# Fused four-layer graph network: the first pair's products begin on the rounded weights, and the first orders of four engines are changed

### What is the reference?

```python
def reference(x, adj, nodemask, ...):          # x (128, 128, 256), adj (128, 128, 128), float32
    # layer 0, the one that the change touches
    deg = jnp.sum(adj, axis=-1, keepdims=True)
    agg = jnp.einsum('bij,bjf->bif', adj, x) / jnp.maximum(deg, EPS)
    out = jax.nn.relu(jnp.einsum('bnf,of->bno', jnp.concatenate([x, agg], axis=2), W))
    x = _layernorm(x + out)
    # layer 1: attention-like weights over nodes, values x @ Wv
    # layer 2: two hypergraph convolutions; their "mixer" is  Dn^-1 H Be^-1 H^T  of H = (adj != 0)
    # layer 3: three hops over a row-normalised transition matrix
    # each layer ends in x = _layernorm(x + layer(x))
    return x
```

### What was edited?

Five things change, all in the first part of the kernel.

- Pair 0's `neighbors` and `self` go through a new function `first_product`: it waits for the high part of the weights and issues the 8 products that use it (high and low part of x), and only then waits for the low part of the weights and issues the last 4. The number of products is the same.
- The 6 warm-up calls (12 products in the profile) become 2 and 2; the second two wait for the low part of graph 0's x of pair 0.
- `neighbors:1` stands ahead of `aggregate:0` on TensorE, and `self:1` ahead of `neighbors:3`.
- Pair 0's mixer copy moves behind the rounding of the weights on ScalarE, its rounding and its rest far behind that; `make_dn:0` moves behind `split_xwb:0` on VectorE.
- A few single tasks of the first pairs change places (`count_edges:4`, `round_xwb:2`, `round_xT:4`, `split_xT:4`, `split_two:0`).

```diff
-KEEP_WARM = (6,)
+KEEP_WARM = (2, 2)

 PE_ORDER
-    mixer:0@0 keep_warm:0@1 neighbors:0@1 self:0@2 aggregate:0@3 neighbors:1@4 neighbors:2@5 neighbors:3@6 aggregate:1@7 aggregate:2@0
-    self:1@1 self:2@3 self:3@2 aggregate:3@4 mixer:1@5 ...
+    mixer:0@0 keep_warm:0@1 keep_warm:1@1 neighbors:0@1 self:0@2 neighbors:1@4 aggregate:0@3 neighbors:2@5 self:1@1
+    neighbors:3@6 aggregate:1@7 aggregate:2@0 self:2@3 self:3@2 aggregate:3@4 mixer:1@5 ...

 DVE_ORDER
-    count_edges:0 invert_count:0 split_first_b:0 split_first_a:0 make_dn:0 split_wb:0 sum_degree:0 split_wa:0
-    invert_degree:0 split_xwb:0 count_edges:1 add_x1:0 count_edges:2 count_edges:3 count_edges:4 split_xwb:1 split_xwb:2
+    count_edges:0 invert_count:0 split_first_b:0 split_first_a:0 split_wb:0 sum_degree:0 split_wa:0 invert_degree:0
+    split_xwb:0 make_dn:0 count_edges:1 add_x1:0 count_edges:2 count_edges:3 split_xwb:1 split_xwb:2 count_edges:4

 ACT_ORDER
-    round_adjT:0 scale_inc:0 round_first_b:0 round_first_a:0 copy_mixer:0 round_mixer:0 round_wb:0 round_wa:0 round_xT:1
-    round_xwb:0 round_xT:2 round_xT:3 scale_agg:0 round_adjT:1 round_adjT:2 round_xwb:1 round_adjT:3 round_adjT:4
-    round_xwb:2 relu_x1:0 round_wv:0 scale_inc:1 ...
+    round_adjT:0 scale_inc:0 round_first_b:0 round_first_a:0 round_wb:0 round_wa:0 copy_mixer:0 round_xT:1 round_xwb:0
+    round_xT:2 round_xT:3 scale_agg:0 round_adjT:1 round_adjT:2 round_xwb:1 round_adjT:3 round_xwb:2 round_adjT:4 relu_x1:0
+    round_wv:0 round_mixer:0 scale_inc:1 ...

 POOL_ORDER
-    split_adjT:0 split_mixer:0 floor_degree:0 split_xT:1 split_xT:2 mask_adj:0 split_xT:3 split_adjT:1 split_adjT:2
-    split_adjT:3 split_adjT:4 split_wv:0 mask_adj:1 floor_degree:1 floor_degree:2 split_two:0 sum_x1:0 split_xT:4 split_xT:5
+    split_adjT:0 floor_degree:0 split_xT:1 split_xT:2 mask_adj:0 split_xT:3 split_adjT:1 split_adjT:2 split_adjT:3
+    split_adjT:4 split_wv:0 split_mixer:0 mask_adj:1 floor_degree:1 floor_degree:2 split_xT:4 sum_x1:0 split_xT:5 split_xT:6

             def keep_warm(t):
+                if t.pair == 1:
+                    pe.wait_ge(S["split_first_a"], count("split_first_a", 0))
                 for _ in range(KEEP_WARM[t.pair]):
                     pe.matmul(bank_of("keep_warm", t)[:, 0:P], warm[:], warm[:], start=True, stop=True)

+            def first_product(bank, t, first, rounded, split):
+                pe.wait_ge(S[rounded], count(rounded, 0))
+                for b, rest in enumerate(("split_first_a", "split_first_b")):
+                    pe.wait_ge(S[rest], count(rest, 0))
+                    for c in range(FC):
+                        for n, nodes in enumerate((xT_hi, xT_lo)):
+                            pe.matmul(halves(bank)[:, b], of(nodes, t)[:, c, b], w0_hi[:, first + c, :], start=b == 0 and c == 0 and n == 0, stop=False,
+                                      skip_group_check=True)
+                pe.wait_ge(S[split], count(split, 0))
+                for b in range(PAIR):
+                    for c in range(FC):
+                        last = pe.matmul(halves(bank)[:, b], of(xT_hi, t)[:, c, b], w0_lo[:, first + c, :], start=False, stop=c == FC - 1,
+                                         skip_group_check=True)
+                return last

             def neighbors(t):
                 bank = take(t, "neighbors")
-                pe.wait_ge(S["split_wb"], count("split_wb", 0))
-                wait_xT(t)
-                for b in range(PAIR):
-                    if t.pair == 0 and b == 1:
-                        pe.wait_ge(S["split_first_b"], count("split_first_b", 0))
-                    last = by_weights(bank, t, b, xT_hi, xT_lo, w0_hi, w0_lo, FC)
+                if t.pair == 0:
+                    last = first_product(bank, t, FC, "round_wb", "split_wb")
+                else:
+                    ...
 # self_product: the same, with first_product(bank, t, 0, "round_wa", "split_wa")
```

More of the change, by code:

```diff
@@ L26 @@
 PE_ORDER = """
-    mixer:0@0 keep_warm:0@1 neighbors:0@1 self:0@2 aggregate:0@3 neighbors:1@4 neighbors:2@5 neighbors:3@6 aggregate:1@7 aggregate:2@0
-    self:1@1 self:2@3 self:3@2 aggregate:3@4 mixer:1@5 mixer:2@6 mixer:3@7 neighbors:4@1 neighbors:5@0 neighbors:6@3
-    aggregate:4@5 make_g:0@6 neighbors:7@1 flip_x1:0@7 aggregate:5@0 mixer:4@3 self:4@4 self:5@2 aggregate:6@5 mixer:5@6
-    keys:0@1 flip_x1:1@7 make_scores:0@3 weigh:0@4 mixer:6@6 mixer:7@1 keys:1@3 flip_x1:2@7 self:6@4 self:7@6 weigh:1@0
@@ new lines @@
+    neighbors:3@6 aggregate:1@7 aggregate:2@0 self:2@3 self:3@2 aggregate:3@4 mixer:1@5 mixer:2@6 mixer:3@7 neighbors:4@1
+    neighbors:5@0 neighbors:6@3 aggregate:4@5 make_g:0@6 neighbors:7@1 flip_x1:0@7 aggregate:5@0 mixer:4@3 self:4@4 self:5@2
+    aggregate:6@5 mixer:5@6 keys:0@1 flip_x1:1@7 make_scores:0@3 weigh:0@4 mixer:6@6 mixer:7@1 keys:1@3 flip_x1:2@7 self:6@4
+    self:7@6 weigh:1@0 aggregate:7@2 flip_x1:3@3 keys:2@1 spread:1@5 values:0@7 keys:3@4 gather_w:1@0 weigh:2@2 flip_x1:4@5
@@ new lines @@
+    values:1@3 flip_x1:5@1 weigh:3@6 keys:4@0 make_bias:0@7 values:2@4 weigh:4@2 keys:5@5 make_mean:0@3 spread:3@1 weigh:5@0
+    values:3@7 mix:0@6 mix:1@2 spread:5@5 values:4@3 gather_w:3@0 hidden_a:0@1 hidden_b:0@6 gather_w:5@5 hidden_b:1@2
+    flip_x1:6@0 hidden_a:1@1 flip_h_b:0@4 flip_h_a:0@5 flip_x1:7@6 values:5@7 keys:6@3 keys:7@0 flip_h_b:1@1 weigh:6@2
+    flip_h_a:1@6 mix:2@7 weigh:7@3 project:0@5 hidden_b:2@4 spread:7@0 mix:3@6 hidden_a:2@7 project:1@2 gather_w:7@3
+    convolve:0@1 hidden_b:3@5 hidden_a:3@0 flip_h_b:2@6 mix:4@7 mix:5@4 flip_h_a:2@1 values:6@3 flip_h_b:3@2 values:7@0
@@ L40 @@
+    convolve:1@5 project:2@6 flip_x3:0@7 flip_h_a:3@3 hidden_a:4@4 hop_two_a:0@1 hidden_a:5@0 mix:6@5 hidden_b:4@2
+    hidden_b:5@6 flip_x3:1@7 hidden_b:6@3 flip_h_a:4@4 flip_h_b:4@0 flip_h_b:5@5 hidden_a:6@2 hop_two_a:1@6 mix:7@7
+    convolve:2@4 flip_h_a:5@0 hop_two_b:0@2 hidden_a:7@5 hop_two_b:1@3 flip_h_a:6@7 flip_h_b:6@4 hidden_b:7@0 project:3@5
     spread_scores:0@7 flip_h_b:7@4 project:4@0 flip_h_a:7@7 spread_scores:1@1 project:5@2 convolve:3@3 convolve:4@6
@@ L84 @@
 ACT_ORDER = """
-    round_adjT:0 scale_inc:0 round_first_b:0 round_first_a:0 copy_mixer:0 round_mixer:0 round_wb:0 round_wa:0 round_xT:1
-    round_xwb:0 round_xT:2 round_xT:3 scale_agg:0 round_adjT:1 round_adjT:2 round_xwb:1 round_adjT:3 round_adjT:4
-    round_xwb:2 relu_x1:0 round_wv:0 scale_inc:1 scale_inc:2 scale_inc:3 round_two:0 round_xwb:3 scale_agg:1 scale_agg:2
-    round_xT:4 round_xT:5 round_xT:6 scale_inc:4 copy_mixer:1 round_mixer:1 copy_mixer:2 round_mixer:2 round_xwb:4
-    round_xT:7 copy_mixer:3 round_xwb:5 round_mixer:3 make_x1:0 round_xwb:6 round_adjT:5 relu_x1:1 relu_x1:2 scale_agg:3
@@ L90 @@
[L90 to L94, removed]
@@ L95 @@
-    make_x2:1 exp_w:3 round_zT:0 prob_w:3 round_zT:1 exp_w:5 double_x2:0 double_x2:1 round_w2:0 prob_w:5 copy_w:3 make_x1:6
-    copy_w:5 make_x1:7 relu_hidden:0 copy_x1T:6 round_x1T:6 round_h_b:0 round_h_a:0 copy_x1T:7 round_x1T:7 relu_hidden:1
-    make_x2:2 copy_keys:6 round_h_b:1 copy_keys:7 round_h_a:1 double_x2:2 round_zT:2 make_x2:3 double_x2:3 round_projected:0
+    round_adjT:0 scale_inc:0 round_first_b:0 round_first_a:0 round_wb:0 round_wa:0 copy_mixer:0 round_xT:1 round_xwb:0
+    round_xT:2 round_xT:3 scale_agg:0 round_adjT:1 round_adjT:2 round_xwb:1 round_adjT:3 round_xwb:2 round_adjT:4 relu_x1:0
@@ new lines @@
+    round_wv:0 round_mixer:0 scale_inc:1 scale_inc:2 scale_inc:3 round_two:0 round_xwb:3 scale_agg:1 round_xT:4 scale_agg:2
+    round_xT:5 round_xT:6 scale_inc:4 copy_mixer:1 round_mixer:1 copy_mixer:2 round_mixer:2 round_xwb:4 round_xT:7
+    copy_mixer:3 round_xwb:5 round_mixer:3 make_x1:0 round_xwb:6 round_adjT:5 relu_x1:1 relu_x1:2 scale_agg:3 round_g:0
+    scale_agg:4 copy_x1T:0 round_xwb:7 round_adjT:6 round_x1T:0 copy_mixer:4 relu_x1:3 scale_inc:5 scale_inc:6 make_x1:1
+    round_adjT:7 scale_inc:7 copy_mixer:5 round_w1:0 copy_keys:0 round_x1T:1 copy_x1T:1 make_x1:2 copy_mixer:6 relu_x1:4
@@ new lines @@
+    scale_agg:5 copy_mixer:7 copy_keys:1 copy_x1T:2 round_x1T:2 scale_agg:6 relu_x1:5 make_x1:3 relu_x1:6 round_wk:0
+    copy_x1T:3 round_x1T:3 scale_agg:7 exp_w:1 copy_keys:2 make_x1:4 prob_w:1 relu_x1:7 copy_w:1 make_x1:5 copy_keys:3
+    round_x1T:4 copy_x1T:4 round_mixer:4 round_bias:0 round_x1T:5 copy_x1T:5 copy_keys:4 copy_keys:5 make_x2:0 make_x2:1
+    exp_w:3 round_zT:0 prob_w:3 round_zT:1 exp_w:5 double_x2:0 double_x2:1 round_w2:0 prob_w:5 copy_w:3 make_x1:6 copy_w:5
+    make_x1:7 relu_hidden:0 copy_x1T:6 round_x1T:6 round_h_b:0 round_h_a:0 copy_x1T:7 round_x1T:7 relu_hidden:1 make_x2:2
@@ L98 @@
+    copy_keys:6 round_h_b:1 copy_keys:7 round_h_a:1 double_x2:2 round_zT:2 make_x2:3 double_x2:3 round_projected:0
     round_zT:3 exp_w:7 prob_w:7 relu_hidden:2 make_x2:4 make_x2:5 double_x2:4 double_x2:5 round_mixer:5 copy_w:7
@@ L112 @@
 POOL_ORDER = """
```

(33 more changed lines are left out.)

### What does the profiler show before the change?

How to read it: one execution, slowest core, us unless ns; L and a number is a source line. 1 busy time by engine, 2 the same in 40 slices (tenths; PEclk the granted TensorE clock), 3 DMA queues, 4 the chain that set the end, 5 groups by cost and what they waited for, 6 DMA issues and landing times.

```text
span 207.3 us, 4820 instructions; the slowest of 8 cores (204.6 to 207.3 us)
## 1 busy us (share of the span) xinstructions
PE 196.7 (95%) x1529; PEld 190.3 (92%) x1529; DVE 158.3 (76%) x525; ACT 147.8 (71%) x325; POOL 144.3 (70%) x259
## 2 busy tenths in 40 slices
PE   8499999999999999999999999999999999999970
PEld 8499999999999988998899889999999999999960
DVE  1347457887659599996799789995688986997993
ACT  4548989999992798755973985394448896767652
POOL 5178999999999989169493940187968395475762
PEclk9969999999999999999999999999999999999995
DMA  5898997768200000000000000001000023002014
GB/s 76 260 248 254 270 213 202 198 153 257 63 25 5 0 2 3 0 0 3 2 2 3 0 0 0 5 0 30 25 0 3 0 77 105 27 26 80 0 54 152
DMA packets 10261, 14.62 MB, mean 71 GB/s; under 512 B 1398, under 2 KB 5884, under 8 KB 10236
## 3 DMA queue, kind: packets, MB, share of 16 engines
q1 hardware_dynamic: 10236, 14.31, 24.6%
HBM read 12.21 MB, written 2.10 MB: 69 GB/s over the span
## 4 chain that ended last, share of the span: by engine, by line
PE 90%; DMA 4%; DVE 3%; SPq 0%; POOLq 0%; ACT 0%; issue 0%; DVEq 0%; POOL 0%
PE bank L833 24%; PE bank L834 24%; PE bank L835 24%; DMA units_middle<-in_w 4%; PE bank L954 4%; PE bank L995 3%; PE bank L853 3%; PE bank L1014 3%; PE bank L985 2%; PE bank L1064 1%; PE bank L863 1%; DVE bank L1607 0%; PE bank L872 0%; PE bank L883 0%; DVE bank L1624 0%; DVE stats L1421 0%
## 5 line engine op out<-in xcount | busy, mean ns | idle before, releaser
L833 PE MATMUL bank<-w_hi,units_split 128*128 128x256 f32 (+1 forms) x160 | 50.9, 318 | 2.9 <-DVE w_lo L1368 2.9
L835 PE MATMUL bank<-w_hi,units_split 128*128 128x256 f32 (+1 forms) x160 | 49.4, 309 | 0.0
L834 PE MATMUL bank<-w_lo,units_split 128*128 128x256 f32 (+1 forms) x160 | 49.3, 308 | 0.0
L833 PEld LDWEIGHTS bank<-w_hi,units_split 128*128 128x128 f32 x160 | 30.8, 192 | 4.1 <-DVE w_lo L1368 3.1
L835 PEld LDWEIGHTS bank<-w_hi,units_split 128*128 128x128 f32 x160 | 30.7, 192 | 1.4
L834 PEld LDWEIGHTS bank<-w_lo,units_split 128*128 128x128 f32 x160 | 30.8, 192 | 1.0
L760 POOL TENSOR_TENSOR rstd<-variance_eps,minus_half 128x2 f32<-128x2 f32 x39 | 27.1, 694 | 3.1
L1180 ACT ACTIVATE units_middle<-units_middle,offset,rstd 128x256 f32<-128x256 f32 x48 | 26.1, 594 | 3.3 <-POOL offset L763 3.0
L1406 DVE TENSOR_TENSOR units_split<-bank,units_split 128x512 fp32r<-128x512 f32 x32 | 21.7, 684 | 6.0 <-ACT units_split L1170 5.6
L1421 DVE BATCH_NORM_STATS2 stats<-units_middle 128x6 f32<-128x256 f32 x48 | 17.4, 410 | 2.7 <-POOL units_middle L780 2.7
L833 PE MATMUL bank<-wk_hi,units_split 128*128 128x256 f32 x64 | 18.4, 288 | 0.0
(11 more groups left out here) (186 smaller groups left out, 673.4 us busy)
## 6 DMA issues: line engine op xcount, KB each, us to landing
xT_in<-in_nodes_t SPq DMA_DIRECT2D x8, 256.0 KB, 8.5
x_in<-in_nodes SPq DMA_DIRECT2D x8, 256.0 KB, 3.8
out<-y_out SPq DMA_DIRECT2D x7, 256.0 KB, 2.0
adjT_in<-in_nodes_t SPq DMA_DIRECT2D x8, 128.0 KB, 6.7
adj_in<-in_nodes_t SPq DMA_DIRECT2D x8, 128.0 KB, 8.2
masks_in<-in_nodes SPq DMA_DIRECT2D x8, 128.0 KB, 5.6
adj_c<-in_nodes_t SPq DMA_DIRECT2D x8, 128.0 KB, 2.5
units_wide<-in_w SPq DMA_DIRECT2D x2, 512.0 KB, 3.8
```

The lines of the kernel that those rows point to most:

```text
L833: pe.matmul(dst, rows[0], columns[0], start=start, stop=False)
L834: pe.matmul(dst, rows[0], columns[1], start=False, stop=False)
L835: return pe.matmul(dst, rows[1], columns[0], start=False, stop=stop)
```

### How long did it take before?

| | before |
|---|---|
| median of 3 executions | 209.4 us (209.03 to 226.57) |
| the profiled execution | 209.06 us, slowest core's span 207.3 us (core 6) |
| spans of the cores | 204.9, 204.6, 204.6, 206.2, 206.7, 205.8, 207.3, 204.8 us |
| mean granted TensorE clock | 0.989, 0.994, 0.994, 0.982, 0.981, 0.991, 0.981, 0.995 |
| core 6, busy | TensorE 196.7 us (95%), VectorE 158.3 (76%), ScalarE 147.8 (71%), GpSimd 144.3 (70%) |
| core 6, what TensorE waited for | 1.0 us for the zeroed warm tile, 2.9 us for `w_lo`; nothing else listed |
| core 6, last warm-up product | begins and ends within 6.13 to 7.63 us |
| granted clock from 12 to 14 us | core 6: 0.50; core 4: 0.50; core 7: 1.00 |

### Did it help?

The edit cost 1.3% of the run time.

The changed kernel takes 210.8 us (median) beside 208.5 us for the kernel before. The ratio of the runs is 1.0126, with a 95% interval of 1.009 to 1.0161: it is 1.3% slower, where 207.6 us and a gain were forecast.

The account below looks back on a forecast made before the run. The slowest core's TensorE, idle only at the start, was taken to bound the kernel. 0.7 + 1.4 - 0.2 - 0.2 = 1.7 us gained if the clock drop vanishes, 0.3 us if not: likeliest 207.6 us, range 206.2 to 209.3.

Parts of the forecast that it names:

- the moved mixer tasks and the small exchanges: Mixer tasks and the rest, moved in the first part: claimed to stand off TensorE's path; no term in the sum.
- 0.2 us at pair 1: At neighbors:1: TensorE gets there near 12.7 us, pair 1's x low part is ready near 12.9; some 0.2 us lost.
- 0.2 us later: Later products run ahead of other engines by up to 2 us more; some gain may become waits, say 0.2 us.
- a way to 210.3 us: Start: fewer warm-ups drop every clock earlier, TensorE stalls on pair 1's late loads; near 210.3 us, no separate chance given.
- The early start: First product: waits for the weights' rounding instead of their low part, starting about 0.7 us earlier, kept nearly whole.
- the fall of the clock behind the first wait: Core 6 after the first wait: half clock costs some 1.4 us; about 60% to vanish, 0.8 us on average.
- its two terms: At the kernel's start: 0.7 us from the earlier first product and 1.4 us from the clock drop vanishing.
- the 0.4 us taken off: Subtracted waits: 0.2 us at neighbors:1 and 0.2 us where later products run ahead of other engines.

### Why was the prediction wrong?

**The main cause of the measured outcome.** The loss comes mostly from one small exchange, in which two tasks changed places on GpSimd and one on ScalarE: GpSimd was to split the x of pair 4 ahead of two tasks that were ready (the low part of a later weight, 1.2 us, and pair 0's sum, 1.3 us). These moves alone, made to the kernel before, cost 1.04% (interval 0.62 to 1.46%) of the 1.26% that the whole change costs, and taking them back out of the changed kernel gave a ratio of 0.9991. The three tasks were moved together, so what each move costs alone is not shown. The mechanism is an engine that works its tasks in the order written: ScalarE rounded x of pair 4 only at 22.05 us, so GpSimd stood idle for 1.45 us with ready work behind the task that it waited for. The Trainium skill's page "TensorE: Matmul & The Clock Gate" says the same of the queues, in Part 1 under "Architectural detail: the array is 16× 32×32, not 1× 128×128": VectorE's and ScalarE's are strict first-in, first-out, and so is GpSimd's for each of its own processors. The trace agrees: on all eight cores GpSimd stood for 1.45 us or a little more and began the two ready tasks only behind the one that it waited for.

**What each part costs on one core.** The time is that of the slowest of eight cores, and a fall of TensorE's clock on one core can make it the slowest. So it helps to look at the single cores. In the nine executions that were profiled, every core on which the clock fell to half has a mean granted clock of 0.987 or less, and every other core 0.988 or more. The same mark sorts the cores of all executions:

| kernel | cores with a fall | mean span of the other cores |
|---|---|---|
| before (27 executions, taken beside the experiments) | 9 of 216 | 204.9 us |
| before, with the new first product and warm-ups | 1 of 80 | 204.6 us |
| before, with only the moves of pair 4's x and the later weight | 21 of 48 | 206.3 us |
| changed, without those moves | 0 of 40 | 205.4 us |
| changed, with the copy of pair 0's keys put first | 0 of 48 | 206.9 us |
| changed | 18 of 40 | 206.9 us |

On a core without a fall the change costs 2.0 us, of which these moves make 1.4 to 1.5 us. The same moves bring most of the falls: 21 of 48 cores have one with these moves alone, and none of 40 in the changed kernel without them. The other new orders together cost the rest: 205.4 us beside 204.6 us, 0.8 us, more than the 0.3 us that the new start gains. On core 0 some of it is seen on GpSimd, where the split of pair 0's mixer (0.74 us) now lies in the same stage.

**How the idle time got to the end.** GpSimd was 70% busy over the whole span (core 6), but in the kernel before it had no wait of over 0.3 us between 12 and 45 us (core 0), and it hands everything on: x of pair 7 was split at 31.08 instead of 29.45 us, and the last step of pair 1's first normalisation came at 39.64 instead of 38.02 us (core 0). With the moves of pair 4's x taken back these came at 29.93 and 38.50 us, so some 1.1 of the 1.6 us come from them. ScalarE stood 0.37 us for that, then worked down its own order, in which a rounding of 1.04 us for a later layer stands ahead of the copy of pair 0's keys. That copy came at 43.07 instead of 41.45 us, and TensorE waited 0.63 us for it. On core 0, the timeline of the changed kernel:

```profile
39.64 0.19 POOL L763 TENSOR_TENSOR offset<-mean_minus,rstd 128x2 f32<-128x2 f32 x1
...
39.87 1.09 ACT L1198 ACTIVATE units_middle<-units_middle,offset,rstd 128x256 f32<-128x256 f32 x2 [0.37 <-POOL offset L763]
...
42.12 1.04 ACT L1147 ACTIVATE w_hi<-units_wide 128x1024 fp32r<-128x1024 f32 x1
43.07 0.57 ACT L1188 ACTIVATE units_middle<-bank 128x512 f32<-128x512 f32 x1
...
43.74 1.13 PE L972 MATMUL bank<-units_middle 128*128 128x128 f32 x8 [0.63 <-issue]
```

Nothing behind that point makes it good. On core 0, pair 0's attention product begins at 42.2 us before and 43.7 us after, and the last group of products starts at 197.5 and 199.1 us.

**The step that failed.** The prediction said of the moved mixer tasks and the small exchanges that they stand off TensorE's path, which put them at nothing, and put all new waits at 0.2 us at pair 1 and 0.2 us later. Yet the moves of pair 4's x and the later weight alone took the kernel before from 207.9 to 210.0 us. The prediction costed each task by who needs it next on TensorE and did not ask, for each of the four orders, what the engine would find unready at the new head of its queue. The page before had the sign of it: GpSimd at 9 tenths or more in every slice from 21 to 72 us. The waits put at 0.4 us came to 2.3 us on core 0: 1.7 us on the low parts of x (0.7 us at pair 1, 1.0 us at pairs 5 and 7) and 0.6 us for the keys. The prediction also named a way to 210.3 us, by warm-ups too few to hold the clock and by a stall on pair 1's late loads. The measured 210.8 us lies near it by luck: no core of the profiled execution had the early fall, and the stall at pair 1 was there but is not what the moves of pair 4's x brought.

**The early start.** The first product no longer waits for the low part of the weights. The prediction put that at 0.7 us, to be kept nearly whole. The first product did begin when the low part was only being made, at 8.90 and 8.88 us on core 6. But with the new product alone TensorE then waited 0.2 to 0.9 us at pair 0's aggregation on seven of eight cores: the rounding of the product's result stands on ScalarE behind the rounding of pair 1's x, and that waits for a load. With the new order `neighbors:1` waits instead, 0.7 us on core 0 and 1.7 us on core 1, where pair 1's x landed at 10.7 us. So behind the first two products it is the load of pair 1 that sets the pace, and 0.7 us was an upper bound. On the cores whose clock did not fall, the new product with the new warm-ups made the span 0.3 us shorter (204.6 beside 204.9 us).

**The clock at the start.** The prediction gave a chance of 60% that the fall of the clock behind the first wait would vanish, with a gain of 1.4 us (13 products at 0.12 us would be 1.6 us). The fall did vanish: cores 3, 4 and 6, whose TensorE idled 2.1 to 2.9 us before the first product, ran at half clock between 8 and 16 us, and none of the eight does after the change, where the wait there is 1.0 us at most. But the length of the idle time does not settle it: in the kernel with only the moves of pair 4's x one core idled 2.14 us there and kept its clock. And the new start does not rule the fall out: in the changed kernel with pair 0's mixer rounded and split later, one core idled 1.89 us ahead of pair 1's products, and its clock fell to half by 14 us. The product and the warm-ups in two parts, without the moves, give a ratio of 0.9974 (0.9943 to 1.0005): some 0.5 us by the point estimate, where the sum had 0.7 and 1.4 us for its two terms before the 0.4 us taken off. The size was too large because the metric is a median and the profile that the 1.4 us was read from was no typical execution: the slowest core has a fall in only 9 of 27 executions of the kernel before (median 208.3 us) and none in the other 18 (207.2 us). For the same reason the sum started too high, near 209.3 us, where the kernel before took 208.5 us beside the changed one.

**A cost that was not thought of.** On two cores of the changed kernel, the slowest one among them, the wait at pair 0's attention product was followed by a fall of the clock. Windows of core 1 (stretch, busy by engine, granted clock, DMA):

```profile
44.00:46.00 2.00, 1.37 (x12) 1.31 (x13) 1.94 (x11) 2.00 (x5) 1.84 (x6) 1.00 0.52 104
46.00:48.00 2.00, 2.00 (x12) 2.00 (x12) 1.46 (x8) 1.69 (x5) 2.00 (x2) 0.53 0.94 322
48.00:50.00 2.00, 2.00 (x13) 2.00 (x13) 1.20 (x6) 1.24 (x4) 1.76 (x4) 0.62 0.68 211
```

12 and 13 products begin in 2 us where 19 do at full clock (as on core 0 in the stretch from 48 to 50 us): 13 lost at 0.12 us, some 1.6 us. From pair 0's attention product to the last product this core took 157.1 us, core 0 155.7 us. By the mean clock of every core the same is seen in all five executions of the changed kernel: the slowest core had a fall each time, and the 18 cores with one spanned 208.3 us, 1.4 us more than the others. With the copy of pair 0's keys put ahead of the rounding for a later layer, the wait was gone on all eight cores of the profile and the fall on all 48 cores of six executions, and the kernel still took 1.0092 times the time before: a wait of 0.6 us for pair 1's keys had taken the place of the one that was gone. There the slowest core spanned 207.6 us in the mean, and 208.8 us in the changed kernel. So the fall adds some 1.2 us to the slowest core, and the late work behind the moves and the other orders, with 2.0 us on every core, is the larger part. The ratios show less of the fall, since the kernel before has falls of its own.

### What carries over to other kernels?

A task may go to the head of an in-order engine's queue only if its operand is ready by the time the engine gets there; check it against the producer's own timeline, since the idle time ahead of it is lost, and a ready task that could have filled it has to be done afterwards all the same. An engine that is 70% busy on average can have no slack in one stage, and here a delay of some 1.5 us there reached the end whole, through engines that work in fixed orders too. Where the time is that of the slowest core, sort the cores by their clock before comparing two kernels. An early start is worth no more than what the next load allows.

### What did the runs show of the hardware that was not expected?

A fall of the clock to half followed a wait of only 0.6 us, where TensorE had been doing 2-column products just before it (the 12 of L885 and L888 in the changed kernel). In the four kernels that had this wait on every core, 11 of 32 core traces show the fall between 44 and 50 us; in the five without it (the kernel before and the changed one with the copy of the keys put first among them), with the same 2-column products, none of 40. The exchange of two tasks on ScalarE that took this wait away took the falls away too, also by the mean clocks (18 of 40 cores with the wait, none of 48 without it); the wait of 0.6 us at pair 1's keys that came in its place, behind products of 129 columns, brought none. The wait of 0.7 us at x of pair 5 in the changed kernel, between products of 256 columns, brought no fall on any core; that the 2-column products are what makes the difference was not tried.
